# Larger per-tile slot counts and longer hub segments in a sparse two-layer graph kernel

**Trace summary.** The page is one execution under the profiler, slowest core; times in us unless marked ns, Lnnn a source line. Parts: engine busy times, 40 slices in busy tenths (PEclk is TensorE's granted clock), DMA queues, the critical chain, the costliest instruction groups (busy, mean ns, idle before and its releaser), DMA issues.

```text
span 2412.4 us, 18903 instructions
## 1 busy us (share of the span) xinstructions
PE 928.0 (38%) x4455; PEld 526.4 (22%) x4522; DVE 1427.2 (59%) x3294; ACT 451.2 (19%) x1516; POOL 1524.0 (63%) x1587
## 2 busy tenths in 40 slices
PE   3675346554554556524589999100000000000000
PEld 1442135322332223323534444000000000000000
DVE  6888988885755645545385556265537666631132
ACT  0651045412133325524500000000000000000000
POOL 0010577552777576677467667777777777777776
PEclk8987668776877778756889999655555555555555
DMA  9999889799988999833542222532242212122221
GB/s 342 408 376 398 330 243 350 266 402 265 338 335 308 323 359 401 308 71 82 159 113 73 86 65 59 137 62 52 60 66 63 60 53 52 52 53 54 54 58 46
DMA packets 155027, 445.50 MB, mean 185 GB/s; under 512 B 34066, under 2 KB 80965, under 8 KB 122014
## 3 DMA queue, kind: packets, MB, share of 16 engines
q1 hardware_dynamic: 80478, 311.93, 34.3%
q0 software_dynamic: 52256, 112.54, 18.7%
q10 hardware_dynamic: 22176, 19.77, 2.6%
HBM read 406.16 MB, written 37.94 MB: 184 GB/s over the span
## 4 chain that ended last, share of the span: by engine, by line
POOL 45%; issue 18%; PE 13%; DVE 11%; DMA 5%; DVEq 4%; ACT 2%; SPq 1%; ACTq 0%; POOLq 0%
POOL ring L611 15%; POOL rec_all L683 14%; PE psV L1115 11%; POOL ring L683 10%; POOL records L597 2%; POOL out L689 2%; DVE words L1243 1%; DVEq L1242 1%; DMA ring<-h_table,srec 1%; POOL y_table L624 1%; DMA srec<-records 1%; DVE words L1234 1%; DVE words L1238 1%; DVEq L1237 1%; PE psH L998 1%
## 5 line engine op out<-in xcount | busy, mean ns | idle before, releaser
L611 POOL DMA_INDIRECT ring<-h_table,srec x512 | 501.4, 979 | 220.8 <-issue 153.9
L942 PE MATMUL psV<-a_buf,bit_ident 128*128 128x512 bf16 x1024 | 319.6, 478 | 220.2 <-DMA a_buf<-in_adj 186.1
L683 POOL DMA_INDIRECT rec_all<-p_table,srec x350 | 334.3, 955 | 107.5 <-issue 105.4
L1125 PE MATMUL psH<-ones_row,flag_col 128*1 128x1 f32 x2 | 0.2, 163 | 704.2 <-DVEq L1587 704.2
L646 POOL DMA_INDIRECT ring<-y_table,srec x193 | 189.2, 980 | 63.5 <-issue 61.7
L1353 DVE TENSOR_REDUCE squares<-rec_all 128x128 f32<-128x768 f32 (+14 forms) x51 | 81.2, 1591 | 240.6 <-DMA rec_all<-p_table,srec 240.4
L683 POOL DMA_INDIRECT ring<-p_table,srec x189 | 180.2, 954 | 57.6 <-issue 57.6
L942 PEld LDWEIGHTS psV<-a_buf,bit_ident 128*128 128x128 bf16 x1024 | 115.0, 115 | 407.5 <-issue 262.9
L1115 PE MATMUL psV<-rec_all,a_buf 128*128 128x512 bf16 x869 | 194.1, 379 | 1.1
L998 PE MATMUL psH<-ring,ident 128*128 128x128 f32 x1024 | 155.7, 316 | 75.5 <-DVEq L1348 36.1
L998 PEld LDWEIGHTS psH<-ring,ident 128*128 128x128 f32 x1024 | 150.3, 231 | 85.8 <-issue 64.6
(11 more groups left out here) (232 smaller groups left out, 2141.1 us busy)
## 6 DMA issues: line engine op xcount, KB each, us to landing
a_buf<-in_adj SPq DMA_DIRECT2D x256, 1024.0 KB
ring<-h_table,srec POOLq DMA_INDIRECT x512
trec<-records ACTq DMA_DIRECT2D x63, 128.5 KB, 5.3
packed<-wbuf ACTq DMA_DIRECT2D x28, 256.0 KB, 7.5
a_buf<-packed SPq DMA_DIRECT2D x7, 1024.0 KB, 5.8
rec_all<-p_table,srec POOLq DMA_INDIRECT x350
h_table<-stage POOLq DMA_DIRECT2D x16, 258.0 KB, 7.9
a_buf<-r_row SPq DMA_DIRECT2D x1, 4096.0 KB, 18.9
```

The source lines that it names most:

```text
L611: pool.indirect_dma_start(ring[:, A_AT[q] + j, :], None, h_table, bass.IndirectOffsetOnAxis(srec_u[g][:, i, LIST + j:LIST + j + 1], 0)).th ...
L683: pool.indirect_dma_start(ring[:, at + j, 0:D] if at < RING else side[:, at - RING + j, :], None, p_table, bass.IndirectOffsetOnAxis(slot, ...
L942: last = pe.matmul(psV[n % 2][:, h * BANK:(h + 1) * BANK].rearrange("p (g n) -> p g n", n=P), bit_ident[:, k, :], rows[:, :, k, :], start= ...
```

**Old kernel.**

- time, median of 3: 2414.26 us (2413.2 to 2414.34)
- time of the profiled execution: 2414.26 us
- its span: 2412.4 us
- GpSimd (POOL) busy: 1524.0 us (63%)
- VectorE (DVE) busy: 1427.2 us (59%)
- TensorE (PE) busy: 928.0 us (38%)
- ScalarE (ACT) busy: 451.2 us (19%)
- chain that ended last: POOL 45%, issue 18%, PE 13%, DVE 11%, DMA 5%

**Task.**

```python
_w = (1.0 + jnp.arange(8192)) ** -0.5; _w = _w / _w.mean()
_pij = jnp.clip(0.000976562 * _w[:, None] * _w[None, :], 0.0, 1.0)
adj = (jax.random.uniform(key, (8192, 8192)) < _pij) | jnp.eye(8192, dtype=bool)   # as float32
...
h = jnp.maximum(_layernorm(x), 0.0)
H = h @ W.T + b; s = H @ a_s; r = H @ a_r
e = jax.nn.leaky_relu(A * s + A * r.T, negative_slope=0.2)
x = x + jax.nn.softmax(jnp.where(A > 0, e, -9e15), axis=1) @ H          # layer 0
h = jnp.maximum(_layernorm(x), 0.0)
out = jnp.maximum(adj @ (h @ weight) + bias, 0.0)
x = x + max over the neighbours n of a row of out[n, :]                  # layer 1
```

**Change tried.** Six slot counts grow by one each: one of group 0, two of group 2, three of group 3. The counts of pass A and pass C grow by these six, those of pass Y (groups 2 and 3 alone) by five. A hub segment holds 31 neighbours and not 27, so each of the three hub tiles has 31 slots; the hub classes are cut anew, six and not seven, with 379 segments and not 383; up to 408 and not 384 entries of a hub's list are kept, in three more rounds of picking. What moves the data is unchanged, as are the order of the tiles and the schedule of the streaming steps.

```diff
-SLOTS = [[22, 12, 11, 10, 9, 9, 8, 7, 7, 7, 6, 6, 5, 5, 4, 3],
+SLOTS = [[22, 12, 11, 10, 9, 9, 8, 8, 7, 7, 6, 6, 5, 5, 4, 3],
          [46, 24, 20, 17, 15, 14, 13, 12, 10, 9, 8],
-         [16, 9, 8, 8, 7, 7, 6, 6, 6, 5, 5, 5, 5, 4, 4, 4, 3, 3, 2, 2],
-         [14, 8, 7, 6, 6, 5, 5, 4, 4, 4, 3, 3, 3, 2, 2, 2]]
+         [16, 10, 9, 8, 7, 7, 6, 6, 6, 5, 5, 5, 5, 4, 4, 4, 3, 3, 2, 2],
+         [14, 8, 7, 6, 6, 5, 5, 5, 4, 4, 4, 3, 3, 3, 2, 2]]
...
-SEG = 27
-HUB_CLASSES = [(0, 1, 14), (1, 2, 10), (2, 4, 8), (4, 10, 6), (10, 25, 4), (25, 66, 3), (66, 128, 2)]
+SEG = 31
+HUB_CLASSES = [(0, 3, 13), (3, 6, 7), (6, 11, 5), (11, 23, 4), (23, 59, 3), (59, 128, 2)]
 HUB_TILES = 3
 HUB_ROUNDS = [18, 8, 7, 6, 6, 5, 5, 5]
 HUB_LIST = 8 * sum(HUB_ROUNDS)
-HUB_KEEP = 384
+HUB_KEEP = 408
```

**Estimate beforehand.** The prediction took GpSimd's stream of indirect DMAs to set the time where most of the change acts. Its terms, 22.7 (pass C) + 6 (pass Y) + 4 (pass A), gave about 33 us more: 2447 us, between 2439 and 2455.

**After the run.** The edit cost 1.2% of the run time.

The change made the kernel slower: 2443.12 us (median of 4 runs, 2442.29 to 2444.61) against 2413.92 us on the same chip, a ratio of 1.0119 with a 95% interval of 1.0107 to 1.0131, or +29.2 us. The forecast was 2447 us, between 2439 and 2455.

A forecast was written before the change was run, and what follows sets the result against it.

The forecast's parts named there:

- The last pass at 18 x 1.26 = 22.7 us: Pass C: each of 18 added gathers costs one GpSimd turn of 1.26 us, all on the path, 22.7 us.
- The middle pass at about 6 us: End of pass Y: GpSimd stands behind VectorE's last row sums; one more tile falls to its last step, about 6 us.
- The first pass at about 4 us: Pass A: group 0's gather is free; group 2's two and some of group 3's three count, about 4 us together.
- the reason given: Pass A: group 0's gather falls ahead of the wait for the next group's ranking (52.6 us in two waits), costing nothing.
- The way to "not slower" that was named: Passes A and Y absorb their eleven; pass C's gathers are latency-limited, filling waits: 2414 us; chance within 0.2%: 0.02.

**Why the prediction was right, and where it was off.**

The main cause: the change adds gathers to GpSimd's stream of indirect DMAs, and in the last pass, which gathers for the maximum, nothing hides them. From its first gather to its last scatter this pass took 859.5 us before and 882.0 us after, 22.5 us for 18 more gathers, 1.25 us each (21.0 us, 1.17 each, in a kernel with only this pass grown); the whole kernel took 29.2 us more. With the longer hub segments alone (twelve of the 18) the kernel took 10.9 us more; with the same new cut of the hub lists but only the old number of gathers, which leaves out the last four neighbours of each segment, it took 2420.1 us where the kernel before took 2423.1 us. So the price is that of the gathers, not of the longer lists, the three more picking rounds on VectorE or the exchange of segments.

- **The last pass at 18 x 1.26 = 22.7 us: right.** It was read off a window in which 317 instructions of GpSimd filled 400 us while the DMA engines were busy for 0.28 of it; a window of the same length after the change holds 317 again. VectorE was busy for 228 us of that window, and GpSimd waited for it for 1.2 us in the whole pass, so neither it nor the DMA engines were the limit, and one more instruction is one more turn. The Trainium skill, Perfetto Trace Analysis, section "DMA Instruction — SWDGE (GPSIMD)", says that the profiled end of such an instruction is the last descriptor's generation and not the end of the data's move. The trace agrees: the last gather before the change is busy from 2398.41 for 0.94 us, and VectorE's reduction of that tile is released by its landing only at 2401.92, 2.6 us after that end.
- **The middle pass at about 6 us: right in its mechanism, by luck in its size.** With that pass alone grown the kernel took 6.9 us more (4.6 to 9.4). The mechanism named was that one more tile's sum falls to the last of the steps in which VectorE unpacks bits for TensorE's dense sum. The trace shows it: that sum begins at 1507.52, behind the last unpacking step, where it stood ahead of it, at 1498.15, before. GpSimd's scatter of that tile moved by 5.6 us against the dense sum, as long as one step takes. So the price is a step and not one for each gather. GpSimd was idle for 4.54 us right before that scatter, so the three added gathers ahead of it took no time of their own. The two behind it took none either: what followed the scatter took as long as before (41.2 us against 41.1), since the last scatters waited less. The forecast's size is close to that of five gathers (6.3 us), and that a step of 5.6 us lies so near is chance.
- **The first pass at about 4 us: too much.** With its six gathers added alone the kernel took 1.4 us more, between -1.0 and +4.1. The forecast put the gather of group 0 at nothing and counted about three of the other five, at 1.28 us each. The two of group 2, both counted, were hidden: from the first gather of that group to the first of group 3 it took 204.3 us before and 204.3 us with them. What shrank in turn were the waits of GpSimd's scatters in that pass for ScalarE's rows, 50.7 to 53.8 us in the five kernels with the old counts, 45.9 and 43.5 us in the two with the new ones. The gather of group 0 cost nothing, as forecast, but not for the reason given: of the 52.6 us of waiting for rankings 42.5 lie before that group's first gather, and the wait behind it (10.14 us before) did not get shorter (11.27 us). Only the three of group 3 can have cost something.
- **A term that the sum lacked: the end of the program.** The DRAIN instruction that closes GpSimd's queue took 9.0 us before and 5.7 us after, 3.3 us less, and it is what both spans end with.
- **The sum.** 33 us were forecast and 29.2 measured. The missed drain (3.3 us) is most of the gap; the overpaid first pass (about 4 us against 1.4) is of the size of what is left, which is below what a single trace resolves: in the five kernels whose first pass is unchanged the middle pass began anywhere between 1219.7 and 1228.7 us.
- **The way to "not slower" that was named** (the last pass limited by latency, so that longer tiles fill idle time) did not happen: what the trace calls issue grew with the count, 0.30 us for each gather.

What stays open: why the drain is shorter. It took 8.9 to 9.0 us in the kernel before, with only the first or only the middle pass grown (6 and 5 more gathers), and with the new hub cut without its gathers; it took 5.7 us in all three kernels in which the last pass has at least twelve more gathers. Whether it is their number, their total over the program or the longer hub tiles was not tried.

**What to carry to other kernels.**

Where a window of the trace shows an engine at a constant number of instructions per microsecond with no wait but its own issue, price an added instruction at the window's length over its count, idle gap included (400 / 317 = 1.26 us), not at its busy time (0.95 us). In passes where that engine also waits for others, look for the waits that come behind the added work and before the next point that something else sets: they are what it is paid from, whatever they are waits for. A plan of steps that shifts by one has a price of its own, the length of a step. Padding a list is work as long as the padding is fetched like the rest: six added slots that hold only the neutral row made the last pass 5.4 to 6.9 us longer, as the difference of runs with 18 and with 12 added gathers.

**What the runs showed of the hardware that was not expected.**

The drain that closes GpSimd's queue is not a constant: 8.95 to 9.00 us in four kernels and 5.68 to 5.73 us in three, with nothing between, though the last few instructions ahead of it are the same scatters. The program alone does not fix it either: in the execution of the changed kernel whose span was 2797.4 us it took 13.1 us. It starts beside the last scatter and ends the span, so a change in the body of the program moved the time by 3.3 us at its very end.
